# Splitting the B rows chunk by chunk, with plain sums in the second chunk and new instruction orders

**Profiler page.** How to read it: one execution, slowest core, us unless ns; L and a number is a source line. 1 busy time by engine, 2 the same in 40 slices (tenths; PEclk the granted TensorE clock), 3 DMA queues, 4 the chain that set the end, 5 groups by cost and what they waited for, 6 DMA issues and landing times.

```text
span 124.5 us, 2614 instructions; the slowest of 8 cores (122.9 to 124.5 us)
## 1 busy us (share of the span) xinstructions
PE 110.0 (88%) x792; PEld 99.7 (80%) x792; DVE 95.0 (76%) x245; ACT 97.7 (78%) x335; POOL 77.7 (62%) x129
## 2 busy tenths in 40 slices
PE   5387999799488998989999999999998999999960
PEld 5175846665366897989999999999997999999960
DVE  3557689998967999999999998999998554313451
ACT  2576899995986999999999789979995348749721
POOL 5014939969598589999999899586976001630000
PEclk9999999999655799999999999999999999999999
DMA  3540198700499999803600000000000000000200
GB/s 84 133 149 0 14 173 271 268 1 8 88 268 232 315 228 309 252 7 95 242 0 11 0 0 0 0 5 0 0 0 5 0 0 5 0 5 0 63 0 21
DMA packets 6685, 10.12 MB, mean 81 GB/s; under 512 B 1560, under 2 KB 3216, under 8 KB 6672
## 3 DMA queue, kind: packets, MB, share of 16 engines
q1 hardware_dynamic: 6252, 9.83, 28.6%
q10 hardware_dynamic: 420, 0.14, 0.4%
HBM read 9.67 MB, written 0.29 MB: 80 GB/s over the span
## 4 chain that ended last, share of the span: by engine, by line
PE 69%; DVE 12%; ACT 5%; POOL 4%; issue 3%; DMA 3%; ACTq 1%; DVEq 0%; POOLq 0%
PE opsum L954 19%; PE hpsum L937 17%; PE ypsum L872 8%; DVE hst L1143 5%; PE hpsum L734 3%; PE ypsum L954 3%; PE vb L937 3%; DMA rows<-in_L_attn_ln_b 3%; POOL pring L509 3%; PE vb L849 3%; PE work L789 2%; ACT decays L624 2%; PE work L896 2%; DVE vb L1117 1%; PE work L894 1%
## 5 line engine op out<-in xcount | busy, mean ns | idle before, releaser
L509 POOL TENSOR_TENSOR pring<-hst,cb 128x512 f32<-128x512 f32 x32 | 40.7, 1276 | 6.7 <-DVE hst L1143 6.1
L624 ACT ACTIVATE decays<-delta,Amat 128x127 f32<-128x127 f32 x128 | 39.9, 394 | 0.0
L1143 DVE TENSOR_TENSOR_SCAN hst<-decays,vb 128x512 f32<-128x512 f32 x32 | 38.2, 1210 | 0.9 <-ACT decays L624 0.8
L672 ACT ACTIVATE hb<-hpsum,late_cols 128x128 f32<-128x128 f32 x112 | 32.3, 368 | 4.0 <-PE hpsum L937 3.7
L954 PE MATMUL opsum<-w,hb 128*128 128x128 f32 x224 | 31.4, 277 | 0.5 <-DVE acc L1198 0.5
L937 PE MATMUL hpsum<-xft,w 128*128 128x128 f32 x224 | 30.3, 276 | 0.0
L954 PEld LDWEIGHTS opsum<-w,hb 128*128 128x128 f32 x224 | 28.0, 192 | 1.0 <-DVE acc L1198 0.9
L937 PEld LDWEIGHTS hpsum<-xft,w 128*128 128x128 f32 x224 | 27.7, 192 | 0.0
L1117 DVE TENSOR_TENSOR vb<-du,vb 128x512 f32<-128x512 f32 x32 | 21.1, 681 | 0.2 <-PE vb L849 0.2
L872 PE MATMUL ypsum<-ident,pring 128*128 128x128 f32 x104 | 17.0, 292 | 1.1 <-POOL pring L509 0.6
L872 PEld LDWEIGHTS ypsum<-ident,pring 128*128 128x128 f32 x104 | 13.3, 151 | 2.3 <-POOL pring L509 0.9
(11 more groups left out here) (139 smaller groups left out, 151.0 us busy)
## 6 DMA issues: line engine op xcount, KB each, us to landing
cb<-c_dram SPq DMA_DIRECT2D x6, 512.0 KB, 6.5
w<-in_L_ffn_W SPq DMA_DIRECT2D x2, 1024.0 KB, 9.8
cb<-c_dram SPq DMA_DIRECT2D x4, 256.0 KB, 6.3
conv_raw<-in_L_attn_conv_w SPq DMA_DIRECT2D x1, 512.0 KB, 4.3
out_x<-xo SPq DMA_DIRECT2D x4, 64.0 KB, 1.6
xs<-in_L_attn_x SPq DMA_DIRECT2D x1, 192.0 KB, 4.0
win<-in_L_attn_W_in ACTq DMA_DIRECT2D x1, 128.0 KB, 2.9
wz<-in_L_attn_W_in SPq DMA_DIRECT2D x1, 128.0 KB, 4.3
```

Source lines behind the costliest of these rows:

```text
L509: pool.tensor_tensor(pring[:, i % RP, :, :, :], hst[:, 2 * p:2 * p + 2, :, :], cb[:, c % CBUF, 2 * p:2 * p + 2, :].unsqueeze(2).broadcast_ ...
L624: act.activation(decays[:, slot(c), n, h, 1:P], delta[:, h, c * P + 1:(c + 1) * P], ACT.Exp, scale=Amat[:, h, n:n + 1]).then_inc(exp_done, 1)
L672: last = act.activation(hb[:, i % HID, f, :], hidden_bank(c, e)[:, f * P:(f + 1) * P], ACT.Relu, bias=late_cols[:, B1C + u:B1C + u + 1])
L1143: dve.tensor_tensor_scan(hst[:, 2 * p:2 * p + 2, :, :].rearrange("p s h t -> p (s h t)"), decays[:, slot(c), 2 * p:2 * p + 2, :, :].rearra ...
```

**Old kernel.**

| what | value |
|---|---|
| time, median of 3 runs | 125.89 us (125.81 to 126.23) |
| profiled execution, own time | 126.35 us |
| its span, slowest core | 124.5 us (cores 122.9 to 124.5) |
| PE busy | 110.0 us, 88% |
| DVE busy | 95.0 us, 76% |
| ACT busy | 97.7 us, 78% |
| POOL busy | 77.7 us, 62% |
| one decay (L624), mean of 128 | 394 ns |
| one pair sum (L516), mean of 12 | 730 ns |

**Computes.**

```python
# per sequence: x [512, 128]
xz = xn @ W_in; xi, z = split(xz)
xc = silu(causal_conv4(xi) + conv_b)
dt_lo, Bm, Cm = split(xc @ W_xp, [8, 24])
delta = softplus(dt_lo @ W_dt + dt_bias)
h_t = h_(t-1) * exp(delta_t * A) + (delta_t * xc_t) * B_t      # 256 x 16 states
y_t = sum_n h_t[:, n] * C_t[n]
y = (y + xc * D_skip) * silu(z) @ W_out
x = x + layernorm(y + residual input)
w = softmax over the top 2 of (xf @ W_router + b_router)
out = x + layernorm(sum_e w_e * (relu(xf @ W1_e + b1_e) @ W2_e + b2_e) + xf)
```

**Patch.** The second `split_xdbl` still copies all of chunks 1 to 3 (now 128 rows of them, not 48) out of PSUM, but splits only chunk 1 from there. A new `split_late` splits chunks 2 and 3 from that copy in SBUF; its place in VectorE's order is the one right behind. No pair sums are made in chunk 1. All four order tables are new; among them, TensorE's filler matmuls (`keep`, items 0 to 5 are run) stand before the gate of chunk 0, the first four sums of chunk 1 before its router, and ScalarE turns to `silu` two states sooner.

```diff
--- before.py
+++ after.py
@@ -22,91 +22,91 @@
 KEEP = 6
-PAIRED = [[0, 0, 0, 0, 0, 0, 0, 0],
-          [1, 0, 1, 0, 1, 1, 1, 0],
-          [0, 1, 0, 1, 1, 0, 1, 0],
-          [1, 1, 0, 0, 1, 0, 0, 0]]
+PAIRED = [[0]*8,[0]*8,[0,1,0,1,1,0,1,0],[1,1,0,0,1,0,0,0]]
 
 TENSOR = {
-    'fill_drive': [0, 2, 3, 4, 6, 12, 13, 20, 22, 23, 24, 31, 35, 46, 52, 60, 61, 69, 73, 77, 91, 97, 100, 106, 116,
...
-    'conv_in': [1, 5, 9, 15],
-    'gate_in': [14, 19],
-    'x_dbl': [18],
-    'time_steps': [21],
-    'keep': [32, 33, 34, 36, 37, 38, 39, 40, 41, 47, 48, 49],
-    'skip': [7, 43, 84, 146],
-    'sum_states': [8, 10, 11, 16, 17, 25, 27, 28, 44, 53, 58, 59, 70, 71, 79, 80, 89, 95, 98, 110, 112, 124, 130,
...
-    'turn_y': [29, 83, 136, 189],
-    'project_out': [30, 86, 139, 192],
-    'turn_f': [42, 99, 152, 201],
-    'layer1': [50, 51, 54, 55, 56, 57, 62, 63, 66, 74, 76, 78, 85, 87, 92, 93, 104, 105, 109, 111, 115, 117, 118,
...
+    'fill_drive': [2, 3, 4, 5, 9, 10, 11, 19, 20, 21, 30, 33, 37, 40, 45, 48, 62, 64, 72, 75, 81, 87, 95, 100, 108,
...
+    'conv_in': [0, 1, 8, 13],
+    'gate_in': [6, 17],
+    'x_dbl': [16],
+    'time_steps': [18],
+    'keep': [23, 24, 25, 26, 28, 31, 39, 46, 50, 51, 53, 54],
+    'skip': [7, 41, 80, 142],
+    'sum_states': [12, 14, 15, 22, 27, 29, 32, 34, 42, 43, 44, 47, 57, 67, 74, 76, 92, 93, 94, 101, 118, 126, 128,
...
+    'turn_y': [36, 82, 136, 186],
+    'project_out': [38, 85, 139, 189],
+    'turn_f': [49, 102, 154, 199],
+    'layer1': [55, 56, 58, 59, 60, 61, 65, 69, 71, 73, 77, 83, 88, 89, 98, 99, 106, 107, 109, 112, 113, 116, 119,
...
-    'decay': [0, 1, 2, 3, 4, 5, 6, 7, 8, 9, 10, 11, 12, 13, 14, 15, 22, 24, 25, 26, 29, 30, 31, 33, 34, 36, 37, 38,
...
-    'silu': [16, 17],
-    'gate_silu': [18, 19],
-    'step_size': [20, 21],
-    'first_decay': [23, 27, 72],
+    'decay': [0, 1, 2, 3, 4, 5, 6, 7, 8, 9, 10, 11, 12, 13, 21, 22, 23, 24, 25, 26, 27, 28, 30, 31, 33, 34, 35, 36,
...
+    'silu': [14, 15],
+    'gate_silu': [16, 17],
+    'step_size': [18, 19],
+    'first_decay': [20, 29, 53],
...
-    'split_xdbl': [21],
-    'drive': [0, 1, 6, 8, 11, 15, 16, 22, 25, 26, 27, 34, 40, 43, 44, 51, 52, 58, 60, 65, 74, 79, 82, 84, 91, 98,
...
-    'scan': [4, 5, 10, 13, 14, 18, 20, 24, 31, 32, 37, 41, 48, 49, 54, 55, 59, 63, 68, 71, 78, 86, 90, 93, 96, 105,
...
-    'gate': [30, 64, 99, 135],
-    'residual': [33, 70, 106, 139],
-    'add_input': [36, 73, 109, 141],
-    'experts_input': [39, 75, 112, 142],
-    'top_two': [42, 83, 115, 145],
+    'split_xdbl': [20],
+    'split_late': [21],
...
+    'drive': [0, 1, 6, 7, 12, 13, 14, 23, 25, 26, 33, 34, 36, 45, 46, 47, 55, 56, 66, 67, 71, 76, 87, 88, 96, 97,
...
+    'scan': [3, 5, 9, 11, 16, 18, 22, 29, 30, 31, 37, 41, 43, 51, 52, 60, 61, 64, 72, 77, 80, 84, 93, 95, 101, 102,
...
+    'gate': [32, 65, 103, 138],
+    'residual': [40, 73, 110, 140],
+    'add_input': [42, 79, 115, 142],
+    'experts_input': [44, 81, 118, 143],
+    'top_two': [50, 85, 123, 146],
...
-    'multiply_c': [1, 3, 7, 11, 15, 18, 20, 28, 38, 40, 42, 45, 48, 52, 54, 56, 59, 61, 64, 67, 69, 73, 76, 79, 83,
...
-    'add_pair': [2, 6, 9, 12, 16, 19, 21, 30, 39, 41, 43, 46, 51, 53, 55, 58, 60, 63, 65, 68, 70, 74, 78, 80, 84, 87,
...
+    'multiply_c': [0, 3, 5, 7, 11, 13, 19, 21, 26, 30, 36, 40, 43, 51, 56, 58, 60, 62, 65, 67, 69, 75, 77, 80, 86,
...
+    'add_pair': [2, 4, 6, 8, 12, 16, 20, 24, 29, 34, 39, 42, 46, 55, 57, 59, 61, 63, 66, 68, 70, 76, 79, 84, 87, 89,
...
@@ -192,7 +192,7 @@
         xc = sb("xc", [P, NH, T])
         gz = sb("gz", [P, NCH, DI])
         xd = sb("xd", [XR, 2, T], F32R)
-        xdc = sb("xdc", [C_ROW + NST, T])
+        xdc = sb("xdc", [XR, T])
         delta = sb("delta", [P, NH, T])
         du = sb("du", [P, NH, T])
         st, mv = sb("st", [P, NCH, 6]), sb("mv", [P, NCH, 2])
@@ -842,7 +842,7 @@
                     last.then_inc(tensor_driven, 1)
                 else:
                     if p == 0:
-                        if c < 2:
+                        if c < 3:
                             pe.wait_ge(xd_ready, c + 1)
                         if c == 0:
                             pe.wait_ge(pick_made, 1)
@@ -1073,16 +1073,23 @@
             def split_xdbl(g):
                 n = P if g == 0 else REST
                 dve.wait_ge(xd_filled, g + 1)
-                dve.tensor_copy(xdc[:, group(g)], work[0:C_ROW + NST, 0:n]).then_inc(xdc_ready, 1)
+                dve.tensor_copy(xdc[:, group(g)], work[0:XR, 0:n]).then_inc(xdc_ready, 1)
                 dve.wait_ge(parity_made, 1)
+                split_rows(g, span(g), work[0:XR, 0:P], work[LOW_ROW:XR, 0:P])
+
+            def split_rows(g, columns, rows_in, low_in):
                 for s in range(2):
-                    dve.tensor_scalar(xd[:, s, group(g)], work[0:XR, 0:n], parity[:, s:s + 1], None, ALU.mult).then_inc(xd_high, 1)
+                    dve.tensor_scalar(xd[:, s, columns], rows_in, parity[:, s:s + 1], None, ALU.mult).then_inc(xd_high, 1)
                 for s in range(2):
                     dve.wait_ge(xd_high, 2 * g + s + 1)
-                    low = xd[LOW_ROW:XR, s, group(g)]
-                    last = dve.scalar_tensor_tensor(out=low, in0=work[LOW_ROW:XR, 0:n], scalar=parity[LOW_ROW:XR, s:s + 1],
+                    low = xd[LOW_ROW:XR, s, columns]
+                    last = dve.scalar_tensor_tensor(out=low, in0=low_in, scalar=parity[LOW_ROW:XR, s:s + 1],
                                                     in1=low.bitcast(F32), op0=ALU.mult, op1=ALU.subtract)
                 last.then_inc(xd_ready, 1)
+
+            def split_late():
+                dve.wait_ge(xdc_ready, 2)
+                split_rows(2, slice(2 * P, T), xdc[:, 2 * P:T], xdc[LOW_ROW:XR, 2 * P:T])
 
             def first_step_input():
                 for h in range(NH):
@@ -1235,6 +1242,8 @@
             for at in steps(VECTOR):
                 for g in due(VECTOR["split_xdbl"], at):
                     split_xdbl(g + 1)
+                for k in due(VECTOR["split_late"], at):
+                    split_late()
                 for k in due(VECTOR["copy_later"], at):
                     if driven(1):
                         copy_later()
```

More of the change, by code:

```diff
@@ L24 @@
 KEEP = 6
-PAIRED = [[0, 0, 0, 0, 0, 0, 0, 0],
[3 rows of a table removed]
+PAIRED = [[0]*8,[0]*8,[0,1,0,1,1,0,1,0],[1,1,0,0,1,0,0,0]]
 TENSOR = {
-    'fill_drive': [0, 2, 3, 4, 6, 12, 13, 20, 22, 23, 24, 31, 35, 46, 52, 60, 61, 69, 73, 77, 91, 97, 100, 106, 116,
-                   125, 132, 133, 149, 161, 163, 169],
-    'conv_in': [1, 5, 9, 15],
-    'gate_in': [14, 19],
-    'x_dbl': [18],
-    'time_steps': [21],
-    'turn_later': [26],
-    'keep': [32, 33, 34, 36, 37, 38, 39, 40, 41, 47, 48, 49],
-    'skip': [7, 43, 84, 146],
-    'sum_states': [8, 10, 11, 16, 17, 25, 27, 28, 44, 53, 58, 59, 70, 71, 79, 80, 89, 95, 98, 110, 112, 124, 130,
-                   131, 147, 154, 156, 176, 177, 180, 184, 186],
-    'turn_y': [29, 83, 136, 189],
-    'project_out': [30, 86, 139, 192],
-    'turn_f': [42, 99, 152, 201],
-    'router': [45, 102, 155, 204],
-    'turn_weights': [64, 120, 170, 217],
-    'output_biases': [68, 123, 173, 220],
[6 rows of a table removed]
+    'fill_drive': [2, 3, 4, 5, 9, 10, 11, 19, 20, 21, 30, 33, 37, 40, 45, 48, 62, 64, 72, 75, 81, 87, 95, 100, 108,
+                   120, 131, 134, 135, 152, 157, 159],
+    'conv_in': [0, 1, 8, 13],
+    'gate_in': [6, 17],
+    'x_dbl': [16],
+    'time_steps': [18],
+    'turn_later': [35],
+    'keep': [23, 24, 25, 26, 28, 31, 39, 46, 50, 51, 53, 54],
+    'skip': [7, 41, 80, 142],
+    'sum_states': [12, 14, 15, 22, 27, 29, 32, 34, 42, 43, 44, 47, 57, 67, 74, 76, 92, 93, 94, 101, 118, 126, 128,
+                   130, 143, 147, 150, 165, 176, 178, 182, 183],
+    'turn_y': [36, 82, 136, 186],
+    'project_out': [38, 85, 139, 189],
+    'turn_f': [49, 102, 154, 199],
+    'router': [52, 105, 158, 203],
+    'turn_weights': [68, 117, 171, 217],
+    'output_biases': [70, 121, 175, 220],
[6 rows of a table added]
                239, 240],
@@ L56 @@
 SCALAR = {
-    'decay': [0, 1, 2, 3, 4, 5, 6, 7, 8, 9, 10, 11, 12, 13, 14, 15, 22, 24, 25, 26, 29, 30, 31, 33, 34, 36, 37, 38,
-              40, 41, 42, 50, 51, 53, 54, 58, 59, 60, 61, 62, 64, 69, 71, 73, 76, 79, 80, 85, 89, 93, 96, 97, 99,
-              100, 103, 104, 114, 115, 116, 117, 122, 123, 130, 131],
-    'silu': [16, 17],
-    'gate_silu': [18, 19],
-    'step_size': [20, 21],
-    'first_decay': [23, 27, 72],
-    'turn_y': [28, 66, 102, 136],
-    'deviation_out': [32, 70, 107, 140],
@@ L66 @@
[L66 to L73, removed]
@@ L74 @@
-    'deviation_o': [137, 144, 157, 168],
+    'decay': [0, 1, 2, 3, 4, 5, 6, 7, 8, 9, 10, 11, 12, 13, 21, 22, 23, 24, 25, 26, 27, 28, 30, 31, 33, 34, 35, 36,
+              37, 39, 40, 41, 43, 45, 46, 47, 54, 55, 62, 63, 64, 65, 66, 69, 71, 72, 82, 83, 87, 90, 94, 96, 97, 99,
+              101, 102, 104, 105, 114, 115, 117, 118, 121, 122],
```

(62 more changed lines are left out.)

**Effect.** Run time went up by 0.85%.

The changed kernel takes 127.12 us (126.79 to 127.35, 4 runs) and the kernel before 125.94 us on the same chip: ratio 1.0085, interval [1.0062, 1.0109]. It is 1.2 us slower.

A forecast was written before the change was run, and what follows sets the result against it. TensorE was taken to bound the kernel from about 50 us; 0.6 us less work there, experts starting at the same time within half a us, and a few waits removed gave 125.3 us, between 124.3 and 126.5 us.

The forecast's parts named there:

- The fillers: TensorE ahead of the gate: fill idle time at 30 to 34 us, may hold the clock, give back 0.8 us.
- VectorE's order: VectorE before chunk 0's gate: split and two drives ahead of scan 7; gate about 0.8 us later, near 37.3 us.
- the earlier copy: VectorE, two states' decays now behind `silu`: split and step sizes begin about 1.4 us sooner.
- The split's own sizes: On VectorE: 1.2 us for chunk 1 alone and 1.8 us for the late two, against 2.3 us before.
- The split in two parts alone: On VectorE: splitting in two parts means about 0.7 us more work, ahead of scans 6 and 7.
- Behind the experts' start: TensorE after experts start: four transposes fewer, 0.4 us, and two spreads fewer, 0.2 us; 0.6 us less work.
- a few waits: GpSimd, relieved of five pair sums of 0.73 us, removes a few waits; no total size given.
- The way to slower that the prediction named: Before the experts: clock falls, later gate and sums delay them 1.5 us, gap unfilled; 126.7 us; chance of slower 0.26.

**Why the prediction was wrong.**

**The measured outcome and its main cause.** 125.3 us was predicted, faster; 127.12 us was measured, 0.85% slower. The gate of chunk 0 comes 2.9 us later in the mean of the cores (38.8 against 35.9 us), and with it the experts, 3.3 us later (47.2 against 43.9 us). The stretch behind their start is 2.2 us shorter (73.25 against 75.47 us), which leaves 1.1 us. Two things make the gate late. With only the filler matmuls (whose results nobody uses) removed the gate came at 37.8 us, so they cost it 1.05 us; the other 1.9 us remain without them and go with what VectorE's new order puts ahead of scan 7, the last scan of chunk 0. What tips the balance to slower is the fillers: without them the experts started 0.9 us sooner, and the ratio fell from 1.0085 to 1.0017 [0.9992, 1.0042], no longer clear of 1.

**The fillers: behind the wait and not in it, and the wrong sign.** The prediction had them fall into TensorE's idle time at 30 to 34 us, hold the clock and pay back 0.8 us. That step failed. TensorE reached them at 32.1 to 33.0 us, behind a wait of 1.87 us for scan 6. On 7 of 8 cores the granted clock fell to 0.50 (1.2 GHz), between 1.9 us before the first filler and 0.2 us behind its start, and the first eight instructions of them took 3.0 to 3.6 us. On the eighth core the clock held through the same wait, they took 1.9 us, and the gate came at 37.3 us against 38.5 to 39.6 on the others: 3.5 us behind the start of scan 7, against 3.5 to 3.9 us on the cores of the kernel without fillers, so there they cost the gate nothing. The Trainium skill, page "TensorE: Matmul & The Clock Gate", section "What's actually happening", says that the gate follows how busy TensorE has recently been. The trace agrees on seven cores, where the clock fell around the wait and the fillers behind it came too late to hold it; why it held on the eighth is open. The prediction also took them for work that fills a hole and overlooked what stands behind them. An engine runs its program in order, the sum of pair 4 stood behind four fillers, the ring into which GpSimd writes its products has three buffers, and GpSimd could not make product 7, the last that the gate needs, before that sum had freed its buffer. Product 7 began 1.3 us behind the end of scan 7 on six cores, 2.3 us on the slowest one, and 0.08 us where the clock had held. Moved behind the projection they did the same to the sums of pairs 8 to 11, and the kernel became slower yet (1.0191).

**VectorE's order: right direction, too small.** The prediction had the gate 0.8 us late from what is put ahead of scan 7. Without any fillers it is 1.9 us late, and scan 7 starts 2.4 us late (34.0 against 31.65 us in the mean). From the copy of `xdc` to scan 7 it is 3.55 us on every core of the kernel before and 6.9 us on every core of the changed one without fillers. Between them stand now scan 6 (1.1 us), drives 8 and 9 with two carries (1.4 us), 0.5 us more of split, and a wait of 0.3 us for the decays, which come behind silu and softplus; 1.0 us comes back by the earlier copy (1.4 us was expected). The split's own sizes were nearly right (1.3 and 1.5 us against 1.2 and 1.8). No run isolates each of these parts. With the rest of chunk 0 put first again scan 7 was back at 31.3 us, which shows that the order is what delays it; but the late split then took 3.4 us ahead of the gate, so how much of the 1.9 us another order would give back was not settled.

**The split in two parts alone.** The prediction gave it 0.7 us more work on VectorE and no time of its own. Taken alone into the kernel before it is 1.0 us more work and costs the gate 0.9 us and the time 1.2% [0.8, 1.7], as 3.3 us of it lie ahead of scan 7 where 2.3 us did. In the changed kernel it runs at a time when GpSimd is idle and costs only 0.5 us more. Moved from there behind drive 9 it ran beside a product of GpSimd and made scan 7 1.6 us later, but gate and experts only 0.4 us. The end came 1.4 us later than in the changed kernel (ratio 1.0179); 1.0 us of that lies behind the experts' start, where the granted clock fell to 0.50 for 3.4 us on five cores and their stretch was 1.5 us longer.

**Behind the experts' start: right direction, too small.** 0.6 us less was predicted from four transposes and two spreads fewer. 2.2 us were measured. On one core TensorE is busy 1.05 us less there, and idle 1.08 us less, which the prediction had named only as a few waits. It isn't the plain sums alone: taken into the kernel before they changed nothing (0.9996), since 0.55 us of added work replaced 0.55 us of waits. It takes the new orders with them: with the pair sums put back into the changed kernel the ratio was 1.0390, the experts started 2.1 us later and the stretch behind was 1.6 us longer. In that stretch the granted clock was also 0.50 for 2.9 to 6.2 us on every core, so the 1.6 us are not the price of the additions alone. Which of the new orders saves the waits was not tested.

**The way to slower that the prediction named** (the clock falls, the later gate and the sums ahead of the router put the experts off by 1.5 us, 126.7 us; chance 0.26) comes nearest to what happened. The clock did fall, but the experts were 3.3 us late, nearly all of it from the gate (gate to experts grew from 8.0 to 8.4 us), and it did not have the fillers stand in the way of sum 4. That its 126.7 us lies near the measured 127.12 us is partly luck: the delay was 1.8 us larger and the gain behind it 1.6 us larger than it assumed.

**What to carry to other kernels.**

A filler matmul costs nothing only if nothing that another engine waits for stands behind it: follow the ring of buffers from the instruction behind the filler before calling the time idle, and take the filler's length at half clock (here 3.6 us and not 1.9), as the wait ahead of it may already have lost the clock. When a run moves an instruction and the time changes, look at the granted clock of every stretch, too: with the late split moved, 1.0 of the 1.4 us that were lost came from the clock in a later stretch and not from the place that was edited. When orders are made anew, follow the last item of the old chunk through every engine; work of the next chunk that fills a gap ahead of it is paid at the gate. The late split, moved to SBUF operands, was fast (1.5 us) only beside an idle GpSimd; beside its products it took 1.7 to 3.4 us.

**What the runs showed that I had not expected.**

The SBUF part of the split depends on its neighbour. The steps of the late split in the changed kernel, where GpSimd is idle, core 2; the three numbers are the shortest, median and longest in ns:

```profile
L1082 DVE TENSOR_SCALAR xd<-work,parity x4: 340/340/341, 11.1 to 27.3; 128x128 fp32r<-128x128 f32 x4
L1082 DVE TENSOR_SCALAR xd<-xdc,parity x2: 345/348/352, 28.3 to 28.6; 128x256 fp32r<-128x256 f32 x2
```

From SBUF 256 columns take as long (348 ns) as 128 columns from PSUM (340 ns). The same instructions behind drive 9, next to a product of GpSimd, core 5:

```profile
L1082 DVE TENSOR_SCALAR xd<-xdc,parity x2: 348/857/1366, 32.8 to 33.1; 128x256 fp32r<-128x256 f32 x2
L1086 DVE SCALAR_TENSOR_TENSOR xd<-xdc,parity,xd x2: 482/483/484, 34.5 to 34.9; 64x256 fp32r<-64x256 f32 x2
```

and with chunk 0 first, core 3:

```profile
L1086 DVE SCALAR_TENSOR_TENSOR xd<-xdc,parity,xd x2: 836/1163/1490, 34.1 to 34.8; 64x256 fp32r<-64x256 f32 x2
```

One step grew from 348 to 1366 ns, another from 484 to 1490 ns; GpSimd's product of 1.27 us stretched to 1.39 and 1.45 us beside them. The Trainium skill, page "SBUF — State Buffer", section "Who interferes with whom", states that VectorE in a two-port mode, which `tensor_scalar` can enter, and GpSimd keep each other out for a whole instruction, and that a VectorE instruction with two SBUF inputs contends with a GpSimd instruction that reads SBUF. The trace agrees: the one step began at about 33.1 us and its excess, 1.02 us, is close to the 1.2 us that were left of the product, which ran to 34.3 us.
